# Row/column products in two halves of 64 stationary columns in an inverse-wavelet kernel on eight cores

## The chip, the cores and the metric

The kernel runs on one Trainium2 chip, as one program on its 8 cores, each with its own share of the channels. The metric is the device time of the slowest core, in microseconds. Nothing passes between cores; each loads its inputs from memory, computes and stores.

## The reference

The input x has the shape (4, 256, 256, 256): batch, height, width, channels, in float32. It is normalized over 32 groups of 8 channels, then an inverse Daubechies-4 wavelet step (8 taps, periodic) is made along height, width and channels, and x is added:

```
def _gn(v, G=32, eps=1e-5):
    g = v.reshape(B_, H_, W_, G, C_ // G)
    m = jnp.mean(g, axis=(1, 2, 4), keepdims=True)
    s = jnp.var(g, axis=(1, 2, 4), keepdims=True)
    return ((g - m) / jnp.sqrt(s + eps)).reshape(v.shape)
...
for axis in range(1, x.ndim):
    s, w = jnp.split(out, 2, axis=axis)
    out = _recon_axis(s, w, h0, h1, axis)
...
x = x + _L0_conv_ref(_gn(x), L0_conv_h)
```

## The kernel before

Each core makes 32 of the 256 output channels, batch after batch (b, 4 of them). A batch is cut into 8 strips of the image (k or n); a strip's input is one tile of `x_ring`, of which there are ten. A strip is cut into 5 ranges (j) with 7, 7, 6, 6 and 6 tiles of the image width (`WIDTHS`).

Two kinds of matrix products do the wavelet on TensorE (PE):

- `channels(b, k, j)` (L359) does the normalization and the channel axis. It makes 5, 5, 4, 4, 4 products (`PRODUCTS`) with a stationary block of `x_ring` (115 rows, 128 columns) and a moving matrix `mc_full` of 96 columns, into one of three banks `ps_c`. ScalarE (ACT, L439) copies the bank into `z`.
- `rows_columns(b, n, j)` (L371) does height and width together. For each of a range's 7 or 6 tiles it makes one product with a stationary block of `z` (128 rows, 128 columns) and a moving matrix `m_hw` of 112 columns, into one of four banks `ps_hw`. Neighbouring products overlap in the bank and are accumulated. VectorE (DVE, L606) adds the bank to the residual in `resid`, and the finished strip is stored.

Everything is float32, and each product of the program stands in the trace as two weight loads (PEld) and two matmuls (PE). So the trace counts 2 x 1024 matmuls of L371 and 2 x 704 of L359.

The order of the work on each engine is the order of the program text. In the main loop PE makes `rows_columns(b, n, j)` and then `channels(b, n + 2, j)`, for the five ranges of each strip. For strip n = 6 there are no channel products; beside n = 7 stand those of the first two strips of the next batch. Three products with the sums of the statistics (L327, twice a batch) and with the mean (L342, `channel_matrix`) stand between.

The prologue comes before the main loop. DVE takes the statistics of the whole first batch as its tiles land (L486), and their sums go over PE: `shift_sums`, `moment_sums`, `channel_matrix`. In between PE runs idle products (L380) on constant operands, whose results nobody reads. The first group of them has several shapes: 24 of 128 columns, then others, among them 10 pairs with 64 stationary columns, one to each half of the PSUM partitions, and behind these 10 pairs with 64 rows. A second group of 36 stands ahead of `moment_sums(0)`, starts when the last strip but one has its statistics, and a third of 12 follows it. Then come the channel products of the first two strips (44 products), and then the main loop.

GpSimd (POOL) makes the wavelet matrices from the taps at the start (L298 to L314; `coef_ready`). `scale_matrix(0)` on DVE waits for them.

Of the kernel before, what the change touches and what calls it, by code (L numbers as in the profile page):

```python
# [10 lines left out]


P = 128
CORES = 8
B, H, W, C = 4, 256, 256, 256
TAPS = 8
# [11 lines left out]
KC = ONES + 1  # L28
# [5 lines left out]
TILES = W // 2 // WP  # L34
QUARTERS = P // CO
STRIPS = H // 2 // SR // QUARTERS
# [3 lines left out]
OWN = 2 * WP * ROWS  # L40
N1 = COLS * ROWS
N2 = THIRDS * CO
# [3 lines left out]
WIDTHS = (7, 7, 6, 6, 6)  # L46
RANGES = len(WIDTHS)
FIRST = [sum(WIDTHS[:j]) for j in range(RANGES)]

PRODUCTS = [-(-WIDTHS[j] * QUARTERS // 2 // THIRDS) for j in range(RANGES)]  # L50
PRODUCT0 = [sum(PRODUCTS[:j]) for j in range(RANGES + 1)]
PT = PRODUCT0[RANGES] * P
SHORT = [PRODUCT0[j + 1] - 1 for j in range(RANGES) if WIDTHS[j] * QUARTERS // 2 % THIRDS]
# [12 lines left out]
BANKS_C, BANKS_HW = 3, 4  # L66
assert TILES == sum(WIDTHS) and max(WIDTHS) * OWN + N1 - OWN <= 512 and SHORT == [4, 9] and PT == 22 * P

# [4 lines left out]
GN = GC * H * W  # L73
LE = (ONLY * H * W - PADS * UNITS * PT) // (P // 2)
NA, NB, NE = 256, 128, LE // RE // 2
# [72 lines left out]
def wavelet_preact_kernel(nc, x, extra, resid_in, h, taps, gmasks, masks, ident, out):  # L148
    with ExitStack() as ctx:
        def sb(name, shape):  # L150
            return ctx.enter_context(nc.sbuf_tensor(name, shape, F32))
# [8 lines left out]
        z = sb("z", [P, TILES, QUARTERS * CO])  # L160
# [4 lines left out]
        h_sb = sb("h_sb", [P, TAPS])  # L165
        gmask_sb = sb("gmask_sb", [P, 6, SIX])
        ones = sb("ones", [P, P])
        idle_rows = sb("idle_rows", [P, 512])
        masks_sb = sb("masks_sb", [P, THIRDS])
        mean_mat = sb("mean_mat", [P, P])  # L170
        m_c = sb("m_c", [P, N2])
        m_hw = sb("m_hw", [P, 2, N1])
# [16 lines left out]
        ps_hw = [ctx.enter_context(nc.psum_tensor(f"ps_hw{s}", [P, 512], F32)) for s in range(BANKS_HW)]  # L189
# [9 lines left out]
        ones_ready = sem("ones_ready")  # L199
# [123 lines left out]
        @block.tensor  # L323
        def _(pe):
            def group_sums(n):

                return nc.tensor.matmul(ps_stat[:, 0:n * KINDS * SIX], ones[:, :],  # L327
                                        shares[:, 0:n].rearrange("p m k g -> p (m k g)"), start=True, stop=True)

            def shift_sums(b):  # L330
                pe.wait_ge(shift_shares_ready, b + 1)
                group_sums(1).then_inc(shift_done, 1)

            def moment_sums(b):

                pe.wait_ge(shares_ready, b + 1)
                group_sums(2).then_inc(moments_done, 1)

            def channel_matrix(b):

                pe.wait_ge(mc_scaled_ready, b + 1)
                nc.tensor.matmul(ps_stat[:, 0:N2], mean_mat[:, :], mc_scaled[:, :], start=True, stop=True  # L342
                                 ).then_inc(mc_done, 1)

            def channels(b, k, j):

                v = b * UNITS + k
                if j == 0:
                    pe.wait_ge(x_loaded[v % RING], 16 * (v // RING + 1))
                    if k == 0:  # L350
                        pe.wait_ge(mc_ready, b + 1)
                g = c_count(b, k, j) - 1
                if g >= BANKS_C:

                    before = g - BANKS_C
                    pe.wait_ge(z_ready, before + 1 + before // (STRIPS * RANGES) * RANGES)
                for n in range(PRODUCTS[j]):
                    q = PRODUCT0[j] + n
                    mm = nc.tensor.matmul(ps_c[g % BANKS_C][:, n * N2:(n + 1) * N2], x_ring[v % RING][0:KC, q * P:(q + 1) * P],  # L359
                                          mc_full[b % 2][0:KC, :], start=True, stop=True)  # L360
                mm.then_inc(c_done, 1)

            def rows_columns(b, n, j):

                pe.wait_ge(z_ready, z_count(b, n + 1, j))
                g = hw_count(b, n, j) - 1
                if g >= BANKS_HW:

                    pe.wait_ge(added, g - BANKS_HW + 1)
                for i in range(WIDTHS[j]):  # L370
                    mm = nc.tensor.matmul(ps_hw[g % BANKS_HW][:, i * OWN:i * OWN + N1], z[:, FIRST[j] + i, :],  # L371
                                          m_hw[:, (n + 1) % 2, :], start=i == 0, stop=i == WIDTHS[j] - 1,
                                          skip_group_check=True)
                mm.then_inc(hw_done, 1)

            def idle(count, rows, stationary, moving, tiles):

                for i in range(count):
                    for at, to, bank in tiles:
                        nc.tensor.matmul(ps_hw[bank][to:to + stationary, 0:moving], ones[at:at + rows, 0:stationary],  # L380
                                         idle_rows[at:at + rows, 0:moving], start=True, stop=True)

            pe.wait_ge(ones_ready, 2)
            idle(24, P, P, P, ((0, 0, 0),))
            idle(10, P, P, N1, ((0, 0, 0),))
            idle(10, P, P, N2, ((0, 0, 0),))
            idle(10, P, KC, N1, ((0, 0, 0),))
            idle(10, P, P, 140, ((0, 0, 0),))
            idle(4, P, N2, 512, ((0, 0, 0),))
            idle(10, P, 64, N1, ((0, 0, 0), (0, 64, 0)))  # L390
            idle(10, 64, P, N1, ((0, 0, 0), (64, 0, 1)))
            shift_sums(0)
            pe.wait_ge(recorded, UNITS - 1)
            idle(36, P, P, P, ((0, 0, 0),))
            moment_sums(0)
            idle(12, P, P, P, ((0, 0, 0),))
            channel_matrix(0)

            pe.wait_ge(coef_ready, 3)
            for j in range(RANGES):  # L400
                for k in range(2):
                    channels(0, k, j)
            for b in range(B):
                for n in range(STRIPS):
                    if n == SHIFT_AT and b + 1 < B:
                        shift_sums(b + 1)
                    if n == SUMS_UNIT and b + 1 < B:
                        moment_sums(b + 1)
                    for j in range(RANGES):
                        rows_columns(b, n, j)  # L410
                        if n + 2 < STRIPS:
                            channels(b, n + 2, j)
                        if n + 1 == STRIPS and b + 1 < B:

                            if j == 0:
                                channel_matrix(b + 1)
                            for r in ((), (0,), (1,), (2,), (3, 4))[j]:
                                for k in range(2):
                                    channels(b + 1, k, r)
# [56 lines left out]
        def _(dve):  # L476
            count = [0]
# [133 lines left out]
                ins.then_inc(added, 1)  # L611

            nc.vector.memset(ones[:, :], 1.0).then_inc(ones_ready, 1)
            nc.vector.memset(idle_rows[:, :], 1.0).then_inc(ones_ready, 1)
            for u in range(UNITS):
                for piece in range(5):
                    unit_stats(u, piece)
# [104 lines left out]
```

## Time and profile before

| what | us |
|---|---|
| median of 3 runs | 457.72 (457.59 to 457.91) |
| the profiled execution, its own time | 457.85 |
| its span, on the slowest core (core 2) | 456.3 |
| spans of the other cores | 451.1 to 453.9 |
| PE busy with matmuls, core 2 | 431.1 |
| ACT busy, DVE busy | 201.0, 242.7 |

The span runs from a core's first to its last instruction, so 1.55 us of the profiled execution's time lie outside the slowest core's span. PE is busy through nearly the whole span; a busy time says that a matmul is in flight, not that it goes at the engine's best rate, so the rates are read from the distance between matmuls. PEclk is the granted clock of TensorE, 1.00 for 2.4 GHz and 0.50 for 1.2 GHz.

### The profile page before, as it was taken

How to read it: one execution, taken by the hardware profiler on the slowest of the kernel's cores; microseconds unless marked ns; L12 is line 12 of the kernel's file. 1: busy time of each engine (PE TensorE's matmuls, PEld its weight loads, DVE VectorE, ACT ScalarE, POOL GpSimd, SP SyncE). 2: the span in 40 equal slices, each digit the busy share in tenths (PEclk: the TensorE clock that was granted, in tenths of full speed). 3: DMA queues.
4: the chain of work that ended last, by engine and by line, in shares of the span. 5: the costliest groups of instructions: out<-in, count | busy, mean ns of one | idle time of the engine just before them, and what ended most of it. 6: DMA issues, size and time to landing. Idle time of an engine off the chain costs nothing.

```text
span 456.3 us, 10110 instructions; the slowest of 8 cores (451.1 to 456.3 us)
## 1 busy us (share of the span) xinstructions
PE 431.1 (94%) x3792; PEld 427.2 (94%) x3792; DVE 242.7 (53%) x522; ACT 201.0 (44%) x386; POOL 20.3 (4%) x42
## 2 busy tenths in 40 slices
PE   8932989999999999999999999999999999999996
PEld 8722979999999999999999999999999999999996
DVE  3599402995557516975565339965575122222233
ACT  0010076443344596344345684434444964443451
POOL 0000300000000000000000000000000000000000
PEclk9975897999999999999999999999999999999999
DMA  7999999377796999998979899999777444444324
GB/s 205 318 338 306 337 336 323 116 226 268 307 346 233 346 303 295 327 309 284 338 287 344 274 295 297 336 340 261 310 234 274 150 176 185 185 175 157 131 93 185
DMA packets 17039, 120.40 MB, mean 264 GB/s; under 512 B 2400, under 2 KB 2912, under 8 KB 5344
## 3 DMA queue, kind: packets, MB, share of 16 engines
q1 hardware_dynamic: 12528, 87.25, 59.3%
q0 software_dynamic: 4464, 32.51, 17.6%
q8 instruction: 31, 0.51, 0.4%
q14 instruction: 16, 0.13, 0.1%
HBM read 86.20 MB, written 33.55 MB: 262 GB/s over the span
## 4 chain that ended last, share of the span: by engine, by line
PE 87%; DMA 5%; SPq 2%; DVE 2%; ACT 2%; issue 1%; DVEq 0%; ACTq 0%
PE ps_hw L371 51%; PE ps_c L359 33%; DMA x_ring<-x 5%; PE ps_hw L380 2%; SPq L261 1%; ACT z L439 1%; DVE records L486 1%; SPq L263 1%; ACT stash L446 0%; PE ps_stat L327 0%; PE ps_stat L342 0%; SPq L247 0%; DVE resid L606 0%; SPq L267 0%; DVE mc_scaled L586 0%
## 5 line engine op out<-in xcount | busy, mean ns | idle before, releaser
L371 PE MATMUL ps_hw<-m_hw,z 128*128 128x112 f32 x2048 | 254.5, 277 | 0.0
L439 ACT ACTIVATE z<-ps_c 64x384 f32<-64x384 f32 (+1 forms) x320 | 161.8, 506 | 180.5 <-PE ps_c L359 177.9
L371 PEld LDWEIGHTS ps_hw<-m_hw,z 128*128 128x128 f32 x2048 | 241.1, 193 | 0.0
L606 DVE TENSOR_TENSOR resid<-ps_hw,resid 128x496 f32<-128x496 f32 (+2 forms) x160 | 99.6, 623 | 180.9 <-PE ps_hw L371 180.5
L359 PE MATMUL ps_c<-mc_full,x_ring 115*128 115x96 f32 x1408 | 179.9, 276 | 2.5 <-ACT z L439 1.9
L359 PEld LDWEIGHTS ps_c<-mc_full,x_ring 115*128 115x128 f32 x1408 | 169.9, 193 | 3.3 <-issue 3.0
L486 DVE BATCH_NORM_STATS2 records<-x_ring 128x6 f32<-128x512 f32 (+1 forms) x192 | 114.3, 636 | 12.7 <-DMA x_ring<-x 12.2
L380 PE MATMUL ps_hw<-idle_rows,ones 128*128 128x128 f32 (+7 forms) x312 | 37.8, 301 | 12.7 <-DVE records L486 10.7
L380 PEld LDWEIGHTS ps_hw<-idle_rows,ones 128*128 128x128 f32 (+4 forms) x312 | 34.8, 201 | 15.3 <-issue 15.1
L319 POOL DMA_DIRECT2D out<-resid x31 | 16.7, 538 | 378.9 <-DVE resid L610 378.9
L446 ACT ACTIVATE stash<-z 64x768 f32<-64x768 f32 (+1 forms) x20 | 17.7, 886 | 0.5
L454 ACT ACTIVATE z<-stash 64x576 f32<-64x576 f32 (+1 forms) x20 | 14.3, 713 | 7.4 <-PE ps_hw L371 6.9
L486 DVE BATCH_NORM_STATS2 records<-x_extra 128x6 f32<-128x376 f32 x32 | 14.8, 534 | 3.5 <-DMA x_extra<-extra 3.5
L459 ACT ACTIVATE std_sb<-var_sb 128x1 f32<-128x1 f32 x4 | 0.8, 203 | 32.9 <-DVE var_sb L570 32.9
L425 ACT ACT_TABLE_LOAD x1 | 1.3, 1283 | 24.3 <-DMA gmask_sb<-gmasks 24.3
L327 PE MATMUL ps_stat<-shares,ones 128*128 128x18 f32 (+1 forms) x16 | 2.9, 260 | 6.2 <-DVE shares L526 6.2
L327 PEld LDWEIGHTS ps_stat<-shares,ones 128*128 128x128 f32 x16 | 2.6, 206 | 6.4 <-issue 6.4
L455 ACT ACTIVATE z<-stash 64x192 f32<-64x192 f32 (+1 forms) x20 | 7.1, 357 | 0.0
L610 DVE TENSOR_TENSOR resid<-ps_hw,resid 128x48 f32<-128x48 f32 x32 | 6.3, 198 | 0.0
L530 DVE TENSOR_TENSOR picked<-ps_stat,gmask_sb 128x36 f32<-128x36 f32 x8 | 1.5, 183 | 4.3 <-PE ps_stat L327 4.3
L298 POOL TENSOR_TENSOR taps_sb<-taps_sb,h_sb 128x496 f32<-128x496 f32 x1 | 1.0, 1010 | 47.5 <-DMA masks_sb<-masks 47.5
L556 DVE SCALAR_TENSOR_TENSOR dev<-records,dev 128x16 f32<-128x16 f32 (+1 forms) x12 | 2.5, 267 | 0.4
(28 smaller groups left out, 23.0 us busy)
## 6 DMA issues: line engine op xcount, KB each, us to landing
x_ring<-x SPq DMA_DIRECT2D x24, 1408.0 KB, 12.5
resid<-resid_in SPq DMA_DIRECT2D x32, 1024.0 KB, 7.8
out<-resid POOLq DMA_DIRECT2D x31, 1024.0 KB, 6.4
x_extra<-extra SPq DMA_DIRECT2D x4, 1504.0 KB, 14.9
x_ring<-x SPq DMA_DIRECT2D x8, 640.0 KB, 20.9
x_ring<-x SPq DMA_DIRECT2D x6, 768.0 KB, 20.4
x_ring<-x SPq DMA_DIRECT2D x2, 512.0 KB, 21.7
out<-resid SPq DMA_DIRECT2D x1, 608.0 KB, 3.2
```

What stands on the lines that cost most here:

```text
L319: pool.dma_start(out[v // UNITS, v % UNITS], resid[v % RS][:, :]).then_inc(stored[v % RS], 16)
L327: return nc.tensor.matmul(ps_stat[:, 0:n * KINDS * SIX], ones[:, :], shares[:, 0:n].rearrange("p m k g -> p (m k g)"), start=True, stop=True)
L359: mm = nc.tensor.matmul(ps_c[g % BANKS_C][:, n * N2:(n + 1) * N2], x_ring[v % RING][0:KC, q * P:(q + 1) * P], mc_full[b % 2][0:KC, :], sta ...
L371: mm = nc.tensor.matmul(ps_hw[g % BANKS_HW][:, i * OWN:i * OWN + N1], z[:, FIRST[j] + i, :], m_hw[:, (n + 1) % 2, :], start=i == 0, stop=i ...
L380: nc.tensor.matmul(ps_hw[bank][to:to + stationary, 0:moving], ones[at:at + rows, 0:stationary], idle_rows[at:at + rows, 0:moving], start=T ...
L439: ins = nc.scalar.activation(to[:, :, q, :], src[q * 64:q * 64 + 64, 0:n * CO].rearrange("p (n c) -> p n c", c=CO), ACT.Copy)
L446: nc.scalar.activation(stash[:, t0:t1, :].rearrange("p t c -> p (t c)"), z[0:64, t0:t1, :].rearrange("p t c -> p (t c)"), ACT.Copy).then_i ...
L454: nc.scalar.activation(z[0:64, t0:t1, 0:c], stash[:, t0:t1, CO:], ACT.Copy)
L455: nc.scalar.activation(z[0:64, t0:t1, c:], stash[:, t0:t1, 0:CO], ACT.Copy).then_inc(z_ready, 1)
L486: return nc.vector.bn_stats(records[:, r, :], view)
L606: ins = nc.vector.tensor_tensor(r, src[:, 0:size], r, ALU.add)
L610: ins = nc.vector.tensor_tensor(r, src[:, own:all_of], r, ALU.add)
```

## The change

Each row/column product is replaced by two with 64 stationary columns each. The first takes columns 0 to 63 of the block of `z` and writes partitions 0 to 63 of the bank; the second takes the other half of both. The moving matrix is the same for both. The idle products keep one shape (128 by 128): the first group goes, the second has 20 products in place of 36, the third keeps its 12. The constant tile `idle_rows` and its memset on DVE go too. In the prologue, `rows_columns(0, 0, j - 1)` now follows the channel products of range j, so that the first strip's row/column products are made among the channel products and not in the main loop.

```
                 for i in range(WIDTHS[j]):
-                    mm = nc.tensor.matmul(ps_hw[g % BANKS_HW][:, i * OWN:i * OWN + N1], z[:, FIRST[j] + i, :],
-                                          m_hw[:, (n + 1) % 2, :], start=i == 0, stop=i == WIDTHS[j] - 1,
-                                          skip_group_check=True)
+                    for at in range(0, P, HALF):
+                        mm = nc.tensor.matmul(ps_hw[g % BANKS_HW][at:at + HALF, i * OWN:i * OWN + N1],
+                                              z[:, FIRST[j] + i, at:at + HALF], m_hw[:, (n + 1) % 2, :],
+                                              start=i == 0, stop=i == WIDTHS[j] - 1, skip_group_check=True)
                 mm.then_inc(hw_done, 1)
...
-            pe.wait_ge(ones_ready, 2)
-            idle(24, P, P, P, ((0, 0, 0),))
-            idle(10, P, P, N1, ((0, 0, 0),))
-            idle(10, P, P, N2, ((0, 0, 0),))
-            idle(10, P, KC, N1, ((0, 0, 0),))
-            idle(10, P, P, 140, ((0, 0, 0),))
-            idle(4, P, N2, 512, ((0, 0, 0),))
-            idle(10, P, 64, N1, ((0, 0, 0), (0, 64, 0)))
-            idle(10, 64, P, N1, ((0, 0, 0), (64, 0, 1)))
+            pe.wait_ge(ones_ready, 1)
             shift_sums(0)
             pe.wait_ge(recorded, UNITS - 1)
-            idle(36, P, P, P, ((0, 0, 0),))
+            idle(20)
             moment_sums(0)
-            idle(12, P, P, P, ((0, 0, 0),))
+            idle(12)
             channel_matrix(0)
 
             pe.wait_ge(coef_ready, 3)
-            for j in range(RANGES):
-                for k in range(2):
-                    channels(0, k, j)
+            for j in range(RANGES + 1):
+                if j < RANGES:
+                    for k in range(2):
+                        channels(0, k, j)
+                if j:
+                    rows_columns(0, 0, j - 1)
             for b in range(B):
                 for n in range(STRIPS):
...
                     for j in range(RANGES):
-                        rows_columns(b, n, j)
+                        if (b, n) != (0, 0):
+                            rows_columns(b, n, j)
                         if n + 2 < STRIPS:
                             channels(b, n + 2, j)
```

What follows is the order of the products on PE at the start of the program, from the matrix of the first batch (L342) on: first before, then after. A row is a line, its output and inputs, the output's shape and how many products in a row are like it.

```order
L342 MATMUL ps_stat<-mc_scaled,mean_mat 128x96
L359 MATMUL ps_c<-mc_full,x_ring 128x96 x44
L371 MATMUL ps_hw<-m_hw,z 128x112 x7
L359 MATMUL ps_c<-mc_full,x_ring 128x96 x5
L371 MATMUL ps_hw<-m_hw,z 128x112 x7
L359 MATMUL ps_c<-mc_full,x_ring 128x96 x5
L371 MATMUL ps_hw<-m_hw,z 128x112 x6
L359 MATMUL ps_c<-mc_full,x_ring 128x96 x4
```

After, row/column products stand in the prologue as well, and the same stretch of PE's program reads:

```order
L342 MATMUL ps_stat<-mc_scaled,mean_mat 128x96
L359 MATMUL ps_c<-mc_full,x_ring 128x96 x20
L372 MATMUL ps_hw<-m_hw,z 64x112 x14
L359 MATMUL ps_c<-mc_full,x_ring 128x96 x8
L372 MATMUL ps_hw<-m_hw,z 64x112 x14
L359 MATMUL ps_c<-mc_full,x_ring 128x96 x8
L372 MATMUL ps_hw<-m_hw,z 64x112 x12
L359 MATMUL ps_c<-mc_full,x_ring 128x96 x8
L372 MATMUL ps_hw<-m_hw,z 64x112 x24
L359 MATMUL ps_c<-mc_full,x_ring 128x96 x22
L372 MATMUL ps_hw<-m_hw,z 64x112 x14
L359 MATMUL ps_c<-mc_full,x_ring 128x96 x5
```

The 44 channel products of the first two strips are now cut in four pieces by row/column products of strip 0, the 22 channel products of strip 2 stand together behind them, and from the last two rows on the alternation of the main loop is the old one, 14 halves for 7 products.

The second place is the end of a batch on PE (strips 6 and 7), first before and then after:

```order
L327 MATMUL ps_stat<-shares,ones 128x36
L371 MATMUL ps_hw<-m_hw,z 128x112 x39
L342 MATMUL ps_stat<-mc_scaled,mean_mat 128x96
L371 MATMUL ps_hw<-m_hw,z 128x112 x7
L359 MATMUL ps_c<-mc_full,x_ring 128x96 x10
```

```order
L327 MATMUL ps_stat<-shares,ones 128x36
L372 MATMUL ps_hw<-m_hw,z 64x112 x78
L342 MATMUL ps_stat<-mc_scaled,mean_mat 128x96
L372 MATMUL ps_hw<-m_hw,z 64x112 x14
L359 MATMUL ps_c<-mc_full,x_ring 128x96 x10
```

The order is the same here; only the number and the shape of the row/column products differ.

## Rows read from the trace of the kernel before

**Rows 1.** Core 2: stretch; busy (count) of PE, PEld, DVE, ACT, POOL; clock; DMA.

```profile
100.00:200.00 100.00, 100.00 (x898) 100.00 (x897) 62.02 (x137) 50.95 (x98) 4.69 (x9) 1.00 0.89 302
```

**Rows 2.** One group by line and shape: count, busy, mean ns, idle time before.

```profile
L371 PE MATMUL ps_hw<-m_hw,z 128*128 128x112 f32 x2048 | 254.5, 277 | 0.0
```

**Rows 3.** Timeline of core 2 near 100 us: start, duration, what, count.

```profile
98.30 1.74 PE L371 MATMUL ps_hw<-m_hw,z 128*128 128x112 f32 x14
...
100.97 1.74 PE L371 MATMUL ps_hw<-m_hw,z 128*128 128x112 f32 x14
...
103.66 1.52 PE L371 MATMUL ps_hw<-m_hw,z 128*128 128x112 f32 x12
...
105.89 1.52 PE L371 MATMUL ps_hw<-m_hw,z 128*128 128x112 f32 x12
```

**Rows 4.** Timeline of short windows, idle products of 64 columns: loads and matmuls.

```profile
20.25 0.16 PEld L380 LDWEIGHTS ps_hw<-idle_rows,ones 128*96 128x96 f32 x1 [0.27 <-issue]
...
20.68 0.59 PE L380 MATMUL ps_hw<-idle_rows,ones 128*96 128x512 f32 x1
...
21.20 0.14 PEld L380 LDWEIGHTS ps_hw<-idle_rows,ones 128*64 128x64 f32 x2 [0.79 <-issue]
...
21.25 0.14 PEld L380 LDWEIGHTS ps_hw<-idle_rows,ones 128*64 128x64 f32 x2
...
21.20 2.14 PE L380 MATMUL ps_hw<-idle_rows,ones 128*64 128x112 f32 x40
...
23.07 0.56 PE L380 MATMUL ps_hw<-idle_rows,ones 128*64 128x112 f32 x4
```

**Rows 5.** The same, first loads of the idle products of 64 rows.

```profile
23.27 0.18 PEld L380 LDWEIGHTS ps_hw<-idle_rows,ones 64*128 64x128 f32 x1
...
23.38 0.19 PEld L380 LDWEIGHTS ps_hw<-idle_rows,ones 64*128 64x128 f32 x2
```

**Rows 6.** Spans of the cores.

```profile
core 2: 456.3 us, clock 0.969
...
core 6: 453.9 us, clock 0.981
```

**Rows 7.** Core 6, idle products of the second group, by stretches of the clock.

```profile
42.66:48.21 5.55, 5.55 (x26) 5.55 (x27) 0.50 0.75 273
48.21:53.30 5.09, 5.09 (x47) 5.09 (x47) 1.00 0.99 335
```

**Rows 8.** Core 6, timeline of the prologue (PE, DVE, POOL).

```profile
48.90 0.48 DVE L526 TENSOR_TENSOR shares<-sums,gmask_sb 128x36 f32<-128x36 f32 x1
...
52.03 0.35 POOL L314 TENSOR_TENSOR m_c<-taps_sb,masks_sb 128x96 f32<-128x96 f32 x1
...
53.42 0.31 PE L327 MATMUL ps_stat<-shares,ones 128*128 128x36 f32 x2
...
55.33 0.16 DVE L582 RECIPROCAL inv<-std_sb 128x1 f32<-128x1 f32 x1 [0.23 <-ACT std_sb L459]
...
57.61 5.57 PE L359 MATMUL ps_c<-mc_full,x_ring 115*128 115x96 f32 x48 [0.51 <-DVE mc_full L591]
...
82.45 1.74 PE L371 MATMUL ps_hw<-m_hw,z 128*128 128x112 f32 x14
```

**Rows 9.** Core 2, timeline of the prologue and a stretch of half clock.

```profile
54.21 0.31 PE L327 MATMUL ps_stat<-shares,ones 128*128 128x36 f32 x2
...
62.05 0.95 ACT L446 ACTIVATE stash<-z 64x896 f32<-64x896 f32 x1
63.02 2.20 ACT L439 ACTIVATE z<-ps_c 64x448 f32<-64x448 f32 x4
...
69.72:76.54 6.82, 6.32 (x30) 0.50 0.94 299
```

**Rows 10.** Core 2, end of the first batch: the matrix's copy and the next channel products.

```profile
156.79 0.25 DVE L591 COPY mc_full<-ps_stat 128x96 f32<-128x96 f32 x1
...
157.49 2.38 PE L359 MATMUL ps_c<-mc_full,x_ring 115*128 115x96 f32 x20
```

More of the change, by code:

```diff
@@ L13 @@
 P = 128
+HALF = P // 2
 CORES = 8
@@ L167, in wavelet_preact_kernel @@
         ones = sb("ones", [P, P])
-        idle_rows = sb("idle_rows", [P, 512])
         masks_sb = sb("masks_sb", [P, THIRDS])
@@ L370, in rows_columns, with idle @@
                 for i in range(WIDTHS[j]):
-                    mm = nc.tensor.matmul(ps_hw[g % BANKS_HW][:, i * OWN:i * OWN + N1], z[:, FIRST[j] + i, :],
-                                          m_hw[:, (n + 1) % 2, :], start=i == 0, stop=i == WIDTHS[j] - 1,
-                                          skip_group_check=True)
+                    for at in range(0, P, HALF):
+                        mm = nc.tensor.matmul(ps_hw[g % BANKS_HW][at:at + HALF, i * OWN:i * OWN + N1],
+                                              z[:, FIRST[j] + i, at:at + HALF], m_hw[:, (n + 1) % 2, :],
+                                              start=i == 0, stop=i == WIDTHS[j] - 1, skip_group_check=True)
                 mm.then_inc(hw_done, 1)
-            def idle(count, rows, stationary, moving, tiles):
+            def idle(count):
                 for i in range(count):
-                    for at, to, bank in tiles:
-                        nc.tensor.matmul(ps_hw[bank][to:to + stationary, 0:moving], ones[at:at + rows, 0:stationary],
-                                         idle_rows[at:at + rows, 0:moving], start=True, stop=True)
-            pe.wait_ge(ones_ready, 2)
-            idle(24, P, P, P, ((0, 0, 0),))
-            idle(10, P, P, N1, ((0, 0, 0),))
-            idle(10, P, P, N2, ((0, 0, 0),))
-            idle(10, P, KC, N1, ((0, 0, 0),))
-            idle(10, P, P, 140, ((0, 0, 0),))
-            idle(4, P, N2, 512, ((0, 0, 0),))
-            idle(10, P, 64, N1, ((0, 0, 0), (0, 64, 0)))
-            idle(10, 64, P, N1, ((0, 0, 0), (64, 0, 1)))
+                    nc.tensor.matmul(ps_hw[0][:, 0:P], ones[:, :], ones[:, :], start=True, stop=True)
+            pe.wait_ge(ones_ready, 1)
             shift_sums(0)
             pe.wait_ge(recorded, UNITS - 1)
-            idle(36, P, P, P, ((0, 0, 0),))
+            idle(20)
             moment_sums(0)
-            idle(12, P, P, P, ((0, 0, 0),))
+            idle(12)
             channel_matrix(0)
             pe.wait_ge(coef_ready, 3)
-            for j in range(RANGES):
-                for k in range(2):
-                    channels(0, k, j)
+            for j in range(RANGES + 1):
[4 more added lines that the diff above has]
+                    rows_columns(0, 0, j - 1)
             for b in range(B):
```

1 line of the change is left out of this document (removed).

## The prediction

> **What bounds the kernel now.** I read the spans of the cores first, then the groups by line and shape, then stretches of the middle, then the timeline at the size of single matmuls, and last the prologue. The spans say which core counts: core 2 has 456.3 us, core 6 comes next with 453.9 [rows 6]. The groups show no idle time before any of the 2048 matmuls of L371 [rows 2], and from 100 to 200 us PE is busy all of the time while DVE is busy for 62% and ACT for 51% [rows 1]. So in the main loop PE is the bound, and the question is at what rate it goes: 898 matmuls in 100 us are one every 111.4 ns. The timeline says the same: a range of 7 row/column and 5 channel products is 24 matmuls and takes 100.97 - 98.30 = 2.67 us, one of 6 and 4 is 20 matmuls and takes 105.89 - 103.66 = 2.23 us [rows 3], 111.6 ns for each, with nothing lost where the kind of product changes. A whole row/column product is two matmuls, 223.3 ns.
>
> Outside the main loop, the prologue can move the end: everything in it ends in the first channel product, and behind that PE first waits for ACT.
>
> **The change, part by part.**
>
> *The two halves.* The idle products of the kernel before contain the new shape by luck: 10 pairs of 64 columns, one to each half of the bank, with the same 112 moving columns. They are 40 matmuls [rows 4]. The first pair's weights are loaded from 21.20 and, since a load starts when the one before it goes into use, the start of the next load at 21.25 is when the first pair begins to stream. The last pair starts at 23.07. That is 19 steps in 1.82 us, 95.8 ns for a pair of matmuls that do the work of one old matmul. A product thus costs 191.7 ns in place of 223.3, 31.7 less. The prologue holds 32 products; the other 992 save 992 x 31.7 ns = **31.4 us**.
>
> *The change of shape.* This is what the old order never paid, and the same idle products show it on both sides. Ahead of them stands a product of 96 columns by 512 whose matmuls start 20.68 - 20.25 = 0.43 us apart; its last one starts at 20.68 and is through at 21.11, but the first load of the 64-column shape starts at 21.20 [rows 4]: 0.09 us in which nothing is loaded or streamed, and then 0.05 for a load that nothing covers. On the way out, the last pair starts at 23.07, and one step later, at 23.17, it has streamed; the first load of the next shape comes at 23.27, and its successor only at 23.38 [rows 4, 5]: again 0.09 to 0.10 of standstill, and then 0.11 of bare load. So from the first load of the half columns to the first load behind them there are 23.27 - 21.20 = 2.07 us, of which 20 steps of a pair are 1.92: 0.15 on top. With the 0.09 ahead and the 0.11 of bare load behind, and less 0.03 (the last channel matmul streams its 96 columns in some 0.08 at the rate of the 512 columns, and needn't fill its 0.112), a visit to the half-column shape costs **0.320 us** over a steady stream at the two rates. The saving of a visit is 7 x 31.7 = 222 or 6 x 31.7 = 190 ns, so each range in the main loop becomes longer, by 98 or 130 ns.
>
> The Trainium skill, "TensorEngine Tiling (Array Packing)", Key Properties, says that a change of the tiling mode, not of the tile alone, drains TensorE. The rows show this from 128 to 64 columns and from 64 columns to 64 rows; no row shows the way from 64 columns back to 128, which the page's sentence includes.
>
> For that way back the bounds are: nothing at all, as at the borders of L371 and L359 now [rows 3], and the 0.09 + 0.11 of the way to 64 rows [rows 5]. I take the second (0.09 and 0.11), the only row in which half columns are left.
>
> *How many visits.* Behind the prologue there are 5 ranges in each of 5 strips of batch 0 and of 6 strips of the other three: 115. Strip 6 stands without channel products and strip 7 of the first three batches has one visit that ends at the matrix (L342) and four at channel products: 15 more. 130 visits x 0.320 = **41.6 us**, and 0.15 for the last way in, at the end.
>
> *The end of a batch.* There the 39 products of strips 6 and 7 become 39 x 31.7 = 1.2 us shorter, while DVE's copy of the matrix goes its way: now it is done at 157.04, 0.45 us before the channel products start [rows 10]. That cover is gone and they wait for part of the difference, which the shape changes shorten: I take 0.2 us in each of three batches, **0.5 us** (0 to 2.4).
>
> *Idle products.* The first group lies beside DVE's first statistics, for which `shift_sums` waits behind it; taking it away gains nothing by itself. It cannot keep the clock either: in the second group core 6 runs at half clock until 48.21 all the same, at 222 ns a matmul and later at 111 [rows 7]. The second group is in the way: on core 6 the statistics are done at 49.38, but their product starts at 53.42 behind the 36 idle products [rows 8]. With 20, that is 40 matmuls, 25 to 48.21 and 15 after, the group ends at 49.9: 3.5 us earlier. Not all of it arrives: the reciprocal, 1.9 us behind that product, also needs POOL's last coefficients, done at 52.38 [rows 8], which costs 0.6. Net **-2.9 us** on core 6.
>
> *Interleaved prologue.* From the first channel product to the first row/column product of strip 1 core 6 takes 82.45 - 57.61 = 24.84 us [rows 8]. PE's work in it is 132 channel and 64 row/column matmuls, 21.9 us at 111.7; 2.9 are waits for ACT. After, it is 14.74 for the channel matmuls, 6.13 for 32 split products, 1.28 for four visits and 0.15 for the next way in: 22.3, and ACT, which needs 2.20 + 0.95 us for a wide range [rows 9] and some 15 us for all five, has its work fed early enough that PE sets the time. Net **-2.4 us**, where PE must wait again 0.
>
> *Sum* for core 6: -31.4 + 41.6 + 0.15 + 0.5 - 2.9 - 2.4 = +5.5, 453.9 becomes 459.4. Core 2 has a stretch of 6.82 us at half clock in its prologue [rows 9], where PE waited for ACT just before; without it about 3.4 are given back, and it goes to 456.3 + 10.8 - 3.5 - 2.4 - 3.4 = 457.8. So another core would be the slowest, at 459.4. The profiled execution took 1.55 us more than its span and 0.13 more than the median: 459.4 + 1.55 - 0.13 = **460.8 us**, slower by 0.7%. A difference below 0.2% could not be told from none.
>
> **The rivals.**
>
> *The way back is free* (ends faster). If leaving the half columns costs no standstill, a visit is 0.226 us and 130 of them 29.4: 460.8 - 12.2 = 448.6; with the load covered too, some 435. For it: the borders between two shapes of 128 columns are free [rows 3]. Against: both ways that the trace does show stand still for the same 0.09. It turns from slower to faster at 0.296 us a visit (3.1 us less than I sum up, that is core 2's 456.3), close to my price. Chance 0.18, and 0.04 for other gains of the kind, such as loads that are pulled ahead across the border.
>
> *The halves don't overlap on real data.* If each pair needed its loads in the open, 0.055 + 0.096 us, a product would take 302 ns and 992 of them 78 us more than now: about 570. Against it stand 20 pairs at 95.8 ns [rows 4], with equal weights for both halves, though. Chance 0.03. The Trainium skill, "TensorE: Matmul & The Clock Gate", Part 3, says that a weight load overlaps matmuls in flight only when their row groups differ, which halves of the columns don't; by that rule it would be this rival, and the pairs of idle products disagree with it, as 95.8 ns is too short for a load and a stream one after the other.
>
> *The clock falls.* Core 2 shows a fall to half clock behind a stretch with waits [rows 9], and the new borders let the array rest for about a tenth of each range. One fall in a prologue costs 3.4 us: 464. Chance 0.10; that it falls in the main loop, and costs tens of us, 0.02.
>
> *More instructions than can be supplied.* A range has 38 matmuls and as many loads in place of 24; the 40 idle ones may have stood ready. If a matmul needed 94 ns to arrive, a range took 3.6 us: over 550. Chance 0.03.
>
> My forecast has the remaining 0.60.
>
> **How the numbers follow.** Slower: 0.56 of my forecast's 0.60, 0.11 of the clock's 0.12, halves and supply 0.06, together 0.73. Faster by over 0.2%: 0.19 of the 0.22 of the free way back and its kind. Within 0.2%: what is left of the three, 0.08. The likeliest case alone spans 458 to 464: 0.015 us on the price of a visit is 2 us, the prologue's 5.3 may be 3, the batch ends 2 more. The range takes in the free way back at its known price, 448.6, and one or two falls of the clock: 448 to 467.
>
> **What the profile after would show.** In the main loop a range of 14 half products twice over, and 10 channel matmuls, should last 2.77 us in place of 2.67, one of 6 and 4 2.36 in place of 2.23; pairs of matmuls 96 ns apart; a load some 0.09 us after the last stream at each border. Strip 6 should be faster: 32 products in 6.1 us. The product of the first batch's sums should come near 50 us, the first channel product near 55, strip 1's first row/column product near 77. I am wrong if the first load of 128 columns follows the last pair without the 0.09, or if pairs stand further apart than 96 ns.

## The result and the profile after

The changed kernel takes 465.8 us (median of 4 runs, 462.4 to 469.01), the kernel before 457.71 (457.59 to 457.91) on the same chip: a ratio of 1.0175, 95% interval 1.0103 to 1.0248. The prediction said 460.8, slower by 0.7%. The direction is right and the time lies in the range, but the point is 5 us too low: the change costs 8.1 us and not 3.1. The profiled execution took 466.11 us.

The spans of its cores come first, since they lie further apart than before (there seven of the eight were at 451.1 to 453.9):

```profile
core 3: 456.9 us, clock 1.000
...
core 5: 463.1 us, clock 0.987
core 6: 458.3 us, clock 1.000
core 7: 464.6 us, clock 0.987
```

Core 6, for which the sum was made, ends at 458.3, 1.1 us under the 459.4 that were predicted. Cores 5 and 7 have a lower clock and end 5 to 6 us later. So there are two questions: what the split costs on every core, and what happened on two of them.

The groups by line and shape of core 7 (count, busy, mean ns, idle time before):

```profile
L372 PE MATMUL ps_hw<-m_hw,z 128*64 128x112 f32 x4096 | 227.6, 263 | 0.1
...
L359 PE MATMUL ps_c<-mc_full,x_ring 115*128 115x96 f32 x1408 | 192.1, 285 | 1.0 <-DVE mc_full L586 0.7
```

The row/column products are 4096 matmuls in place of the 2048 of [rows 2], and still no semaphore holds them. The stretch that answers to [rows 1], on core 7 (stretch, then busy time and count of PE, PEld, DVE, ACT and POOL, clock, DMA share, GB/s):

```profile
100.00:200.00 100.00, 99.86 (x1382) 91.73 (x1382) 59.78 (x130) 49.94 (x96) 4.25 (x8) 1.00 0.85 291
```

The loads have dropped from 100.00 to 91.73 us, since at the borders nothing is loaded for a while (the next windows show how long). VectorE falls a little too, so less work is done in the same 100 us. The timeline at the size of ranges, to be held against [rows 3]:

```profile
111.22 1.56 PE L372 MATMUL ps_hw<-m_hw,z 128*64 128x112 f32 x28
112.71 1.35 PE L359 MATMUL ps_c<-mc_full,x_ring 115*128 115x96 f32 x10
113.99 1.37 PE L372 MATMUL ps_hw<-m_hw,z 128*64 128x112 f32 x24
115.29 1.13 PE L359 MATMUL ps_c<-mc_full,x_ring 115*128 115x96 f32 x8
116.36 1.37 PE L372 MATMUL ps_hw<-m_hw,z 128*64 128x112 f32 x24
```

113.99 - 111.22 = 2.77 us and 116.36 - 113.99 = 2.37 us, where 2.77 and 2.36 were predicted and 2.67 and 2.23 stood before. A single visit to the half columns, from short windows around 201 us (the last channel products, the first loads of halves, the last pair, the first load behind it):

```profile
200.93 0.50 PE L359 MATMUL ps_c<-mc_full,x_ring 115*128 115x96 f32 x3
...
201.47 0.14 PEld L372 LDWEIGHTS ps_hw<-m_hw,z 128*64 128x64 f32 x2
...
202.57 0.27 PE L372 MATMUL ps_hw<-m_hw,z 128*64 128x112 f32 x2
...
202.77 0.19 PEld L359 LDWEIGHTS ps_c<-mc_full,x_ring 115*128 115x128 f32 x1
```

From the first load of halves to the first load behind them are 202.77 - 201.47 = 1.30 us, of which 12 steps of a pair are 12 x 0.0958 = 1.15: 0.15 on top, as in [rows 4]. The last pair starts at 202.57 and has streamed one step later, at 202.67; the next load comes at 202.77. The way back to 128 columns, which no row of before showed, stands still for 0.10 us as the way to 64 rows did in [rows 5].

On core 6 the pieces of the span compare as follows; the points that divide them are the first channel product and strip 1's first row/column product, in [rows 8] before and here after:

```profile
48.28 0.38 PE L327 MATMUL ps_stat<-shares,ones 128*128 128x36 f32 x2
...
52.64 0.43 PE L342 MATMUL ps_stat<-mc_scaled,mean_mat 128*128 128x96 f32 x2 [1.22 <-DVE mc_scaled L581]
...
53.58 4.68 PE L359 MATMUL ps_c<-mc_full,x_ring 115*128 115x96 f32 x40 [0.51 <-DVE mc_full L586]
...
76.23 1.56 PE L372 MATMUL ps_hw<-m_hw,z 128*64 128x112 f32 x28
```

| piece, core 6 | before, us | after, us | change | predicted |
|---|---|---|---|---|
| to the first channel product | 57.61 | 53.58 | -4.0 | -2.9 |
| from there to strip 1 | 24.84 | 22.65 | -2.2 | -2.4 |
| from there to the end | 371.45 | 382.07 | +10.6 | +10.85 |
| span | 453.9 | 458.3 | +4.4 | +5.5 |

The third piece hides two errors that cancel. Up to the start of the last matmul (449.28 before, 452.65 after) it grew by 9.6 us only, and 1.0 us is a longer way from there to the end of the span.

The same prologue on core 7, TensorE first (to the first ranges of two strips that follow each other), then what it waited for on VectorE and GpSimd:

```profile
49.16 0.31 PE L327 MATMUL ps_stat<-shares,ones 128*128 128x36 f32 x2
49.30 2.92 PE L380 MATMUL ps_hw<-ones 128*128 128x128 f32 x24
54.58 0.43 PE L342 MATMUL ps_stat<-mc_scaled,mean_mat 128*128 128x96 f32 x2 [2.35 <-DVE mc_scaled L581]
55.52 7.87 PE L359 MATMUL ps_c<-mc_full,x_ring 115*128 115x96 f32 x40 [0.51 <-DVE mc_full L586]
...
83.00 1.56 PE L372 MATMUL ps_hw<-m_hw,z 128*64 128x112 f32 x28
...
95.64 1.56 PE L372 MATMUL ps_hw<-m_hw,z 128*64 128x112 f32 x28
...
53.24 0.16 DVE L577 RECIPROCAL inv<-std_sb 128x1 f32<-128x1 f32 x1 [1.91 <-POOL m_c L314]
...
52.72 0.34 POOL L314 TENSOR_TENSOR m_c<-taps_sb,masks_sb 128x96 f32<-128x96 f32 x1
```

The sums' product is through at 49.47, the 12 idle products (24 matmuls) last until 52.22, and then PE stands for 2.35 us, since VectorE's reciprocal waits 1.91 us for GpSimd's last coefficients. Two microseconds after the wait ends, the granted clock goes to its lower level, 1.2 GHz, and stays there for 10.24 us (columns as above):

```profile
53.00:56.57 3.57, 1.48 (x11) 1.38 (x12) 1.12 (x5) 0.00 (x0) 0.07 (x1) 1.00 1.03 335
56.57:66.81 10.24, 10.24 (x64) 9.79 (x63) 0.49 (x1) 6.21 (x10) 0.00 (x0) 0.50 0.99 335
```

The first channel product of core 7 comes 55.52 - 53.58 = 1.9 us later than core 6's. From there to strip 1 core 7 takes 83.00 - 55.52 = 27.48 us and core 6 22.65, so the stretch at half clock costs 4.8 us. These two make up the 6.3 us between the spans, less 0.5 that core 7 gains behind them.

### The profile page after: what moved, and what is told of

Same layout as the page of the kernel before. It is cut to its first block, busy times and chain, and to the rows that moved or that the text cites. A ratio compares the mean times of both kernels' runs of the same rounds, so it can differ in the third digit from the quotient of the medians.

```text
span 464.6 us, 13709 instructions; the slowest of 8 cores (456.9 to 464.6 us)
## 1 busy us (share of the span) xinstructions
PE 413.7 (89%) x5592; PEld 380.8 (82%) x5592; DVE 242.1 (52%) x521; ACT 201.3 (43%) x386; POOL 20.3 (4%) x42
## 4 chain that ended last, share of the span: by engine, by line
PE 87%; SPq 6%; DMA 4%; POOL 1%; issue 1%; DVE 0%; DVEq 0%; POOLq 0%
PE ps_hw L372 47%; PE ps_c L359 39%; DMA masks_sb<-masks 4%; SPq L261 3%; SPq L263 2%; SPq L268 0%; SPq L269 0%; PE ps_stat L342 0%; POOL taps_sb L301 0%; POOL taps_sb L298 0%; PE ps_stat L327 0%; SPq L267 0%; POOL m_hw L309 0%; SPq L247 0%; DVE resid L601 0%
## 5 line engine op out<-in xcount | busy, mean ns | idle before, releaser
L372 PE MATMUL ps_hw<-m_hw,z 128*64 128x112 f32 x4096 | 227.6, 263 | 0.1
L372 PEld LDWEIGHTS ps_hw<-m_hw,z 128*64 128x64 f32 x4096 | 198.3, 137 | 12.8 <-issue 0.5
L359 PE MATMUL ps_c<-mc_full,x_ring 115*128 115x96 f32 x1408 | 192.1, 285 | 1.0 <-DVE mc_full L586 0.7
L380 PE MATMUL ps_hw<-ones 128*128 128x128 f32 x64 | 9.2, 311 | 11.0 <-DVE records L481 11.0
L380 PEld LDWEIGHTS ps_hw<-ones 128*128 128x128 f32 x64 | 8.9, 225 | 11.1 <-issue 11.1
L342 PE MATMUL ps_stat<-mc_scaled,mean_mat 128*128 128x96 f32 x8 | 1.8, 305 | 2.4 <-DVE mc_scaled L581 2.4
L342 PEld LDWEIGHTS ps_stat<-mc_scaled,mean_mat 128*128 128x128 f32 x8 | 1.2, 188 | 3.0 <-issue 2.7
```

The source lines that it names most:

```text
L372: mm = nc.tensor.matmul(ps_hw[g % BANKS_HW][at:at + HALF, i * OWN:i * OWN + N1], z[:, FIRST[j] + i, at:at + HALF], m_hw[:, (n + 1) % 2, :] ...
L380: nc.tensor.matmul(ps_hw[0][:, 0:P], ones[:, :], ones[:, :], start=True, stop=True)
```

## The experiments

Theory A: a visit to the half columns costs 0.32 us, more than it saves, and on some cores the late coefficients leave PE idle ahead of the matrix (L342), behind which the clock falls. The main rival, theory C: the half columns themselves make the clock fall. Fifteen fetches of instructions more than before, and now and then a gap without a semaphore, also made the supply of instructions a suspect.

### The split alone, and the rest without it

`halves_only` is the kernel before with nothing but this:

```
 for i in range(WIDTHS[j]):
+    for at in range(0, P, HALF):
-        matmul(ps_hw[..][:, ..], z[:, FIRST[j] + i, :], m_hw..)
+        matmul(ps_hw[..][at:at + HALF, ..], z[:, FIRST[j] + i, at:at + HALF], m_hw..)
```

> The kernel before with the split of the row/column products alone; idle products and order of the prologue are the old ones. Theory A (each visit to the half-column shape costs 0.320 us at its two borders, each product saves 31.7 ns): 1024 products save 32.4 us, 135 visits cost 43.2, the batch ends and the last way in 0.6, so 11.4 us over the kernel before: about 469. Theory B (the change is slower because the clock falls in the new prologue; the split itself is about even): no difference, 457 to 460. In the profile A wants 12.64 us for a strip with channel products against 12.06 before, and 6.1 to 6.2 for strip 6.

Measured: 468.93 us (467.98 to 471.61), ratio 1.0216 (1.0169 to 1.0263): some 10 us (7.7 to 12.0) over the kernel before, where A says 11.4. Its ranges on core 0 repeat every 124.53 - 121.75 = 2.78 us:

```profile
121.75 1.56 PE L373 MATMUL ps_hw<-m_hw,z 128*64 128x112 f32 x28
...
124.53 1.56 PE L373 MATMUL ps_hw<-m_hw,z 128*64 128x112 f32 x28
```

`whole_products` is the reverse: the changed kernel with the products of before.

```
-    for at in range(0, P, HALF):
-        matmul(ps_hw[..][at:at + HALF, ..], z[.., at:at + HALF], m_hw..)
+    matmul(ps_hw[..][:, ..], z[.., :], m_hw..)
```

> The changed kernel with whole row/column products of 128 columns; its idle products and its interleaved prologue stay. Theory A: the prologue gains about 5 us a core (2.9 from the idle products, 2.4 from the order), and where PE waits over 2 us for the coefficients just ahead of the first channel products, the clock can still fall and give back some 3.5 on the slowest core: 450 without a fall, 452 to 454 with one. Theory C (the clock falls because half columns and their borders leave the array too idle in the prologue): no fall in it, 450 or less, and all cores at a clock of 0.997 or more from 50 to 70 us.

Measured: 456.32 us (454.55 to 458.15), ratio 0.9923 (0.9896 to 0.995), 2 us over the forecast. Without any half columns the fall is there on cores 4 and 7. Core 4, the product of the matrix and the stretch behind it:

```profile
55.15 0.43 PE L342 MATMUL ps_stat<-mc_scaled,mean_mat 128*128 128x96 f32 x2 [1.02 <-DVE mc_scaled L580]
...
56.57:66.80 10.23, 10.23 (x50) 10.23 (x50) 0.00 (x0) 6.21 (x10) 0.00 (x0) 0.50 1.00 332
```

So C is refuted for the prologue. The new prologue is worth less than its own sum of -5.3 us because the slowest core has the fall.

### The wait ahead of the matrix

`longer_cover` bridges the wait with more idle products: `idle(12)` becomes `idle(18)`.

> The changed kernel with 18 idle products in place of 12 behind the first batch's sums, 1.3 us more of work while PE waits for the coefficients. Theory A (the fall of the clock comes from that wait): no core falls to half clock at 55 to 67 us, the slowest core is at 459 to 461, 460 to 462.5 in all, with a spread between runs of 1 us and not of 6. Theory C (the clock falls because of the half columns): falls as before on one or two cores, 463 to 469.

Measured: 466.65 us (463.61 to 468.28), ratio 1.0147 (1.0099 to 1.0195). The time misses A's forecast. In its profile no core falls between 55 and 67 us; in two of the other three executions one core has a mean clock of 0.988 or 0.989, as core 7 had with its fall in the prologue (0.987), but where that fall lay no trace shows. In the profile core 0 has another kind of gap, one that no semaphore explains ("issue"), and a fall at 256.2, for 3.4 us, behind it:

```profile
252.76 0.43 PE L359 MATMUL ps_c<-mc_full,x_ring 115*128 115x96 f32 x2 [0.22 <-DVE mc_full L586]
254.33 2.46 PE L359 MATMUL ps_c<-mc_full,x_ring 115*128 115x96 f32 x18 [1.14 <-issue]
```

`early_consts` takes away what the coefficients wait for. Three small loads that SyncE issued behind the first batch's x go ahead of most of it, behind the masks of the statistics:

```
 if v == 2:
     sp.dma_start(gmask_sb..)
+    sp.dma_start(h_sb..); sp.dma_start(taps_sb..); sp.dma_start(masks_sb..)
 ...
-sp.dma_start(h_sb..); sp.dma_start(taps_sb..); sp.dma_start(masks_sb..)
```

It ran beside `changed_again`, the changed kernel unaltered.

> The changed kernel once more, unaltered, on the chip of the runs beside it. Both theories: 462 to 469, with spans of 457 to 461 on cores without a fall of the clock and without a gap in PE's instructions, and 463 to 468 on one to three cores with one.

> The changed kernel, with the loads of the taps, their table and the masks issued behind the third strip's load and not behind the last one's, so that POOL has its coefficients long before the first batch's sums. Theory A (the wait for the coefficients ahead of the first matrix opens a gap on PE, and the clock falls behind it): the matrix follows 3.25 us behind the first batch's sums on every core, no gap of 1 us there, no fall at 55 to 57 us, the first channel product 1 to 2 us earlier on the cores that waited; 460 to 463 in all, 3 us under the changed kernel. Theory C (the half columns let the clock fall): falls as before. Theory E (what widens the spread are stalls of PE in the middle of a group of products, with no semaphore ahead of them, since instructions come late): no fall at 55 us, but still a core with such a stall later, and 463 to 467 in some of the runs.

Measured on one chip: changed_again 466.73 us (464.7 to 467.07), ratio 1.0215 (1.0168 to 1.0261), with waits ahead of the matrix of 2.18, 1.22 and 2.97 us and falls on cores 1, 3 and 5 (spans 463.9 to 465.5, the others 457.1 to 459.1); early_consts 462.83 us (462.49 to 463.44), ratio 1.0140 (1.0098 to 1.0182), 3.9 us less. Core 0 of early_consts, GpSimd's last coefficients, the two products, and the clock behind them:

```profile
29.03 0.35 POOL L314 TENSOR_TENSOR m_c<-taps_sb,masks_sb 128x96 f32<-128x96 f32 x1
...
51.79 0.32 PE L327 MATMUL ps_stat<-shares,ones 128*128 128x36 f32 x2
...
55.04 0.43 PE L342 MATMUL ps_stat<-mc_scaled,mean_mat 128*128 128x96 f32 x2 [0.18 <-DVE mc_scaled L581]
...
60.00:70.00 10.00, 10.00 (x129) 9.29 (x128) 1.37 (x2) 9.26 (x16) 0.00 (x0) 1.00 0.98 315
```

The coefficients are done 23.7 us earlier than core 7's in the changed kernel (52.72), the wait is 0.18 us on all cores, and the clock stays at 2.4 GHz. The other executions agree. In the eight of the changed kernel (those of changed_again among them) the mean clock of the slowest core is 0.983 to 0.987, but for one execution with 0.998, the fastest at 462.4; in the four of early_consts no core is below 0.996. Against the kernel before on their chip (457.06) 5.8 us are left of 9.7. `whole_early` joins this edit with the whole products:

> The changed kernel's prologue with the early constants, and whole row/column products. Theory A (the wait for the coefficients lets the clock fall, whatever the products are): no fall at 55 to 57 us where the same kernel with late constants had them on two to three cores a run; 448.5 to 451.5 in all, 5 us under it, and the difference to the kernel with early constants and halves is that of the borders, 11 to 12 us. Theory F (whole products fall for another reason, the waits for ACT in the prologue): falls stay, 453 to 457.

Measured: 455.14 us (453.5 to 456.25), ratio 0.9897 (0.9851 to 0.9943): no fall near 55 us, as expected, but 3.6 us above the upper end of the forecast (the profiled spans are 446.1 to 452.8, and the slowest, core 3, falls at 240.5 behind a wait of 1.47 us). Between it and early_consts, which differ in the split alone, lie 1.0140 - 0.9897 = 0.0243 of 457 us, 11.1 us: the price of the half columns, 11 to 12 by A.

Over all profiles with the new prologue, those of the next sections included, the fall at 55 to 57 us stands on 7 of 24 cores with 12 idle products and late constants, on 1 of 24 with 18 idle products (behind a wait of 0.97 us), and on none of 48 with early constants. The seven are among the ten cores of the 24 that waited over 1 us; of the fourteen that waited 0.17 to 0.87 us none fell. That the wait brings it is shown so far; why one core falls behind 1.02 us and others not behind 1.21 to 2.11 stays open.

### Fewer visits

`one_visit` is longer_cover with the order within strips 0 to 5 changed, all row/column products of a strip and then all channel products, one visit per strip in place of five (the test that skips strip 0 of the first batch is left out here):

```
 if n + 2 < STRIPS:
+    for j in range(RANGES): rows_columns(b, n, j)
+    for j in range(RANGES): channels(b, n + 2, j)
-    for j in range(RANGES): rows_columns(b, n, j); channels(b, n + 2, j)
```

> As with the longer cover, and in the main loop all five ranges' row/column products of a strip (32) stand together, ahead of all its channel products (22), for strips 0 to 5; strip 7 stays as it is. The number of products and halves is the same, but 23 strips pay one visit in place of five, 92 visits fewer. Theory A (the cost is at the borders): 92 x 0.320 = 29.4 us less than with the longer cover, about 432, and 11.36 us for a strip. Theory D (the halves are slower by product in the real kernel, by their accumulation or by the number of instructions): no gain, 460 or so; if the four banks or VectorE then hold PE up, up to 1 us a strip less of a gain, 455.

Measured: 452.94 us (450.62 to 454.71), ratio 0.9853 (0.9812 to 0.9895); A's 432 missed. Core 1 shows that the visit costs what A says:

```profile
100.62 6.35 PE L372 MATMUL ps_hw<-m_hw,z 128*64 128x112 f32 x128
106.91 5.15 PE L359 MATMUL ps_c<-mc_full,x_ring 115*128 115x96 f32 x44
111.99 6.35 PE L372 MATMUL ps_hw<-m_hw,z 128*64 128x112 f32 x128
```

An undisturbed strip is 111.99 - 100.62 = 11.37 us; with five visits it is 95.64 - 83.00 = 12.64 (core 7 of the changed kernel, above). Four visits fewer are 1.27 us, 0.319 each. The best core ends at 434.8, the others up to 450.8, as core 6's waits tell (what waited for what: us in all, times, longest):

```profile
DVE records L485 <- DMA x_ring<-x: 47.0, 18, 7.0
...
PE ps_hw L372 <- issue: 5.0, 5, 1.5
PE ps_hw L372 <- DVE resid L605: 4.4, 5, 1.6
```

VectorE, at the speed that PE now has, waits 47.0 us for x (27.9 on core 6 of longer_cover), and its late additions make PE wait. `one_visit_light` lightens the queues; it leaves out the residual but for a 32nd of it (64 of 2048 columns, and the loads of the first four strips whole), so its output lacks most of what is added:

```
-sp.dma_start(resid[s][:, :], resid_in[..])
+some = CHUNK if v < RS else OWN
+sp.dma_start(resid[s][:, 0:some], resid_in[.., 0:some])
```

> The order with one visit a strip, and the residual's loads cut to an eighth from the fifth strip on (64 of 2048 columns a row are 1/32; the rest of the residual is what the buffer held, so this part of the sum is left out), which takes some 27 MB off the DMA queues of a core. Theory A with the DMA as what held the order back (x lands late for the statistics, and instructions land late): no wait of DVE for x behind the prologue, no stall of PE between products, 11.37 us for each strip, slowest core at 433 to 437 and 435 to 439 in all. Theory D (the order itself holds PE up, by the four banks of the row/column products and VectorE's statistics between its additions): the waits for VectorE's additions stay, 445 to 452.

(The eighth in that text is the 32nd here.) Measured: 440.09 us, ratio 0.962 (0.9562 to 0.9679). Six cores end between 429.3 and 433.4, and VectorE's wait on core 6 shrinks:

```profile
DVE records L486 <- DMA x_ring<-x: 18.7, 14, 5.4
...
194.69 5.54 PE L360 MATMUL ps_c<-mc_full,x_ring 115*128 115x96 f32 x25 [2.31 <-issue]
```

PE's waits for the additions, 4.4 us in one_visit, are gone on this core. So the full queues, and x in them, are the greater part of what held one_visit; the edit lightens every transfer, and it does not tell x from the others. The second row is why cores 0 and 6 still end at 436.4 and 438.6: a gap without a semaphore, and a fall of the clock that begins in it or just behind it. `one_visit_early` is one_visit with 12 idle products and the early constants:

> One visit a strip, with the early constants and the changed kernel's idle products. Theory A: the border's saving of 29.4 us on PE stays, the falls at 55 us go, and what holds it up are late loads of x (VectorE's statistics and the additions behind them) and late instructions: 443 to 450, 5 us under the same order with late constants. If the falls were not the prologue's, 450 to 455.

Measured: 447.5 us, ratio 0.973 (0.9662 to 0.9798), as expected, and faster than the kernel before. `strip6_halves` is whole_early with halves only in strips 6, and in the last strip, where no channel products stand between:

```
+split = n == SUMS_UNIT or (b, n) == (B - 1, STRIPS - 1)
+for at, size in ((0, HALF), (HALF, HALF)) if split else ((0, P),):
```

> As the one beside it, with halves only where row/column products stand alone: strip 6 of each batch and strip 7 of the last. Theory A: 5 strips save 1.01 us each, four visits cost 0.32 (the last one half of it), so 4 us less on PE than with whole products alone; of the last strip's microsecond nothing may be left, as the last stores already set the end: 445 to 448. Theory D (halves gain nothing in the real kernel): as with whole products, 449 to 451.

Measured: 450.99 us (449.45 to 452.21), ratio 0.9808 (0.9763 to 0.9853): 4.15 us under whole_early. The difference is as expected; the time is higher because whole_early's was.

### No border at all

`all_halves_early` splits the channel products as well, so that only one shape is left; early constants, order of the changed kernel:

```
+for at in range(0, P, HALF):
+    matmul(ps_c[..][at:at + HALF, ..], x_ring[..][0:KC, q * P + at:q * P + at + HALF], mc_full..)
```

> The changed kernel with the early loads of the constants, and the channel products split as well, in halves of 64 stationary columns to each half of their bank. No change of shape is left in the main loop but at the products of the statistics. Theory A (the border costs, the halves gain): no standstill at the borders; a pair of 96 moving columns every 82 to 84 ns in place of 112, so a channel product 165 ns and a strip 6.13 + 3.6 = 9.8 us; PE alone would end near 375 us, but then the loads of x, 120 MB at some 310 GB/s, are the bound: 390 to 415. Theory D (halves are slower by product in the real kernel): 455 or more.

Measured: 442.95 us (440.4 to 446.76), ratio 0.971 (0.9644 to 0.9776), the fastest that computes everything, and yet 28 us over the upper end expected. (The 120 MB in that text are all that a core moves, not x alone.) Core 1, a stretch of its timeline, and its longest waits:

```profile
201.83 0.99 PE L374 MATMUL ps_hw<-m_hw,z 128*64 128x112 f32 x16 [1.66 <-issue]
202.64 0.83 PE L360 MATMUL ps_c<-mc_full,x_ring 115*64 115x96 f32 x16
203.31 1.32 PE L374 MATMUL ps_hw<-m_hw,z 128*64 128x112 f32 x24
204.46 0.83 PE L360 MATMUL ps_c<-mc_full,x_ring 115*64 115x96 f32 x16
...
PE ps_hw L374 <- issue: 21.0, 16, 3.1
PE ps_c L360 <- issue: 18.0, 11, 3.3
```

Between the two kinds of product there is no standstill now: 8 pairs of 96 columns take 203.31 - 202.64 = 0.67 us, 84 ns each, 12 of 112 columns 204.46 - 203.31 = 1.15 us, 96 ns each. It is the change of shape that costs, not the change of operands. But PE stands for 21.0 + 18.0 us in gaps that no semaphore explains. One row of the queue table each, first of the changed kernel, then of this one (packets, MB, share):

```profile
q8 instruction: 46, 0.75, 0.7%
```

```profile
q8 instruction: 57, 0.93, 0.9%
```

The instructions come in fetches of 16 KB (0.93 MB / 57): 31 before, 46 after, 57 here. Gaps without a semaphore, behind the first 60 us, where the next matmul starts over 0.6 us after the one before it, by how close PE's instructions (loads and matmuls) stand in a stream:

| kernel | ns for an instruction | gaps on a core, us in all |
|---|---|---|
| before | 2670 / 48 = 56 | none |
| after, changed_again, early_consts | 2770 / 76 = 36 | none, but one of 1.2 in 24 cores |
| one_visit | 11370 / 344 = 33 | 2.8 to 6.5 |
| all_halves_early | 84 / 4 to 96 / 4 = 21 to 24 | 33 to 48 |

The records of the fetches in the same trace settle what the gaps are: each of the 174 on the eight cores ends 0.7 to 1.6 us behind the end of a fetch of this queue, though the fetches stand some 6.7 us apart. PE stands because its next instructions have not come.

`all_halves_light` is this kernel with the cut residual loads of one_visit_light (the same part left out), to see whether the fetches are late because the queues are full.

> All products in halves, early constants, and the residual's loads cut to a 32nd from the fifth strip on (that part of the sum is left out), some 28 MB less on a core's queues. Open is why PE stands still in the middle of groups for 33 to 48 us a core with all halves. Theory E (instructions are fetched behind the data: the queues are at 0.87 to 0.99 of their time): the stalls without a semaphore shrink to a third or less, and the time to 400 to 415. Theory G (the fetch itself takes longer than 256 instructions last at this rate, whatever the queues do): the stalls stay at 30 to 45 us, and the time at 430 or more.

Measured: 427.27 us, ratio 0.9287 (0.9242 to 0.9333), between E and G. Core 1's waits:

```profile
PE ps_c L361 <- issue: 16.5, 9, 4.4
PE ps_hw L375 <- issue: 12.9, 7, 5.1
```

16.5 + 12.9 = 29.4 us are left of 39.0, and 24 to 36 of 33 to 48 over all cores (from matmul to matmul, as in the table). The load of the queues is part of it. The larger part stays open: a fetch itself lasts 0.9 to 2.6 us in both traces, less than the 256 x 21 ns = 5.4 us of G, but when it was asked for they don't show.

## Why the prediction was right in direction and 5 us low

*The split.* Right. Pairs stand 96 ns apart on real data, the halves overlap, and strip 6 takes 6.18 us on core 6 in place of 7.21 (6.1 predicted). Core 7's rows show the 39 products of strips 6 and 7 together:

```profile
146.54 7.70 PE L372 MATMUL ps_hw<-m_hw,z 128*64 128x112 f32 x156
```

The Trainium skill, "TensorE: Matmul & The Clock Gate", Part 3, has a weight load overlap matmuls in flight only when the row groups differ; the 96 ns pairs disagree with this line, with loads and streams of column halves side by side. In its paragraph on the mechanism the Trainium skill also lets a load go ahead that targets the background weight buffer; which of the two stands behind the pairs no run here shows.

*The price of a visit.* Right: 0.320 us predicted from idle products, 0.319 from one_visit against the order by ranges, and the 0.10 us of the way back, the one part that was taken over from another pair of shapes, stands in the trace. The rival of the free way back is refuted. The Trainium skill, "TensorEngine Tiling (Array Packing)", Key Properties, says that a change of mode drains TensorE; the trace agrees, in both directions.

*The batch ends.* Taken as 0.5 us; PE's waits for the copied matrix are some 0.2 us in all. The visits that end at the matrix cost some 0.14 us less than the others. Together that is more than half of the 1.2 us by which the third piece stayed under its sum on PE.

*The interleaved prologue.* -2.2 us on core 6 where -2.4 was predicted, and PE waits for ACT no more.

*The idle products.* This step failed. It saw that the reciprocal would need GpSimd's last coefficients and priced that with "0.6", a delay, net -2.9. The sums' product came even earlier than predicted (48.28 and 49.16 for "49.9"). On core 6, without a fall, the term was larger, -4.0, by luck: its coefficients were ready at 51.12, against 52.38 before, and over the eight cores that moment lies between 51.1 and 53.1. But the delay leaves PE with nothing to do for 1 to 3 us once its 12 idle products are through, and behind that the clock falls on two cores of this profile and three of the next. The text had the fall as a rival with a chance of 0.10, at 464, close to what came, and looked for it at the borders and behind waits for ACT, not behind the wait that its own step had just made. Early constants give 3.9 us back. The kernel is still slower than before without the fall (1.0140), so the direction did not rest on it.

*The slowest core.* The sum was made for one core, and the time is that of the slowest of eight. What strikes each core by chance, as this fall does (7 of 24), must be taken as nearly certain for the slowest. A smaller part lies at the end: from the start of the last matmul to the end of the span pass 4.0 to 6.5 us after, 3.9 to 4.6 before. The four cores of early_consts that end at 461.3 to 461.9 have 6.4 to 6.9 us there, the other four 4.5 to 5.5. The cause is open: the half columns alone don't bring it, as halves_only has 3.7 to 4.9, and the new prologue alone doesn't either, as whole_early has 3.9 to 4.2.

*More instructions than can be supplied.* As a rival for this change it is out: one gap of 1.2 us in 24 cores. At the closer spacing of all_halves_early it is what holds PE.

## What to carry to other kernels

Price a new instruction shape by the visit and not by the product: here each product gained 32 ns and each change of shape there and back cost 320 ns, so it pays from 11 products in a row, and the 6 or 7 of a range lose. Where a step lets one input arrive earlier, ask which input is late next, what TensorE does in that wait, and on how many of the eight cores it may happen, for the slowest sets the time. A split doubles the instructions; read how close they stand and whether gaps without a semaphore appear.

## What the runs showed of the hardware

- Two halves of 64 stationary columns run as a seamless stream, 84 ns a pair for 96 moving columns and 96 ns for 112, where matmuls with 128 stationary columns come every 111.5 ns or so for either.
- TensorE can run short of instructions: at 21 to 24 ns each it stood 33 to 48 us in 15 to 26 gaps a core, each of 0.6 us and more, and each of these gaps ended 0.7 to 1.6 us behind the end of a fetch of instructions; at 36 ns it hardly ever stood.
- Behind a wait of 1 to 3 us ahead of the first matrix the clock was at 1.2 GHz for 10.2 us (13.7 on one core) on seven cores (on one of them from the end of the wait on) and at 2.4 GHz on three with waits of 1.21 to 2.11 us; with a wait of 0.18 us it stayed at 2.4 GHz there on all 48 cores seen.
